# Lag between the FFN's products and its sums of squares: three groups of products instead of two

**Profiler page.** How to read it: one execution, slowest core, us unless ns; L and a number is a source line. 1 busy time by engine, 2 the same in 40 slices (tenths; PEclk the granted TensorE clock), 3 DMA queues, 4 the chain that set the end, 5 groups by cost and what they waited for, 6 DMA issues and landing times.

```text
span 1905.8 us, 28108 instructions; the slowest of 8 cores (1888.0 to 1905.8 us)
## 1 busy us (share of the span) xinstructions
PE 1641.1 (86%) x8432; PEld 764.8 (40%) x8432; DVE 1016.0 (53%) x1793; ACT 797.1 (42%) x1405; POOL 642.6 (34%) x672
## 2 busy tenths in 40 slices
PE   5899899986888878887887999879986999879994
PEld 2454445443333334333433444424443444434442
DVE  1675424446654555555564644844565544844665
ACT  3562225134432332323345554434543554544553
POOL 0000000011564654635451343443334443443334
PEclk9899999997999989998999999989998999989997
DMA  7572101035654564655656200320005000330004
GB/s 222 179 243 67 67 1 40 28 86 155 205 169 135 177 192 130 195 146 177 202 175 208 91 1 1 128 94 1 1 23 199 1 1 1 110 111 1 1 23 154
DMA packets 70319, 197.27 MB, mean 104 GB/s; under 512 B 14112, under 2 KB 14112, under 8 KB 70176
## 3 DMA queue, kind: packets, MB, share of 16 engines
q1 hardware_dynamic: 35808, 98.17, 16.0%
q0 software_dynamic: 29760, 80.54, 13.9%
q10 hardware_dynamic: 4608, 16.78, 2.8%
HBM read 141.67 MB, written 54.53 MB: 103 GB/s over the span
## 4 chain that ended last, share of the span: by engine, by line
PE 55%; DVE 20%; issue 10%; DMA 6%; POOL 4%; ACT 3%; DVEq 1%; ACTq 0%; SPq 0%; POOLq 0%
PE PQf L614 11%; PE AV L638 7%; PE PQf L698 7%; PE PQf L605 6%; PE AV L573 5%; PE PQf L721 5%; PE AV L698 3%; DVE yA L944 3%; PE AV L721 2%; DVE bn L778 2%; DVE xr L935 2%; DVE bn L779 2%; DVE xr L944 2%; DMA sct<-scT 2%; PE AV L680 2%
## 5 line engine op out<-in xcount | busy, mean ns | idle before, releaser
L614 PE MATMUL PQf<-RK,qT 128*128 128x512 bf16 (+3 forms) x1152 | 275.1, 385 | 95.5 <-DVE tw L899 52.6
L638 PE MATMUL AV<-RK,ptr 128*128 128x512 bf16 x1056 | 256.7, 385 | 8.8 <-ACT xr L1131 7.0
L847 DVE TENSOR_SCALAR_CACHE_REDUCE SR<-PQf 128x512 f32<-128x512 f32 (+1 forms) x144 | 93.1, 647 | 227.3 <-PE PQf L614 184.3
L1120 ACT COPY ptr<-PT 128x512 bf16<-128x512 bf16 (+1 forms) x144 | 78.7, 546 | 305.3 <-PE PT L627 305.1
L614 PEld LDWEIGHTS PQf<-RK,qT 128*128 128x128 bf16 x1152 | 110.5, 102 | 234.4 <-issue 140.7
L476 POOL TENSOR_TENSOR gTA<-yA 128x512 bf16<-128x512 f32 x96 | 100.5, 1049 | 230.2 <-ACT yA L1098 230.1
L416 POOL DMA_DIRECT2D qwt<-qwT x48 | 28.8, 600 | 423.7 <-PE AV L638 396.1
L476 POOL TENSOR_TENSOR gTB<-xr 128x512 bf16<-128x512 f32 x96 | 114.6, 1200 | 112.5 <-DVE xr L935 112.5
L638 PEld LDWEIGHTS AV<-RK,ptr 128*128 128x128 bf16 x1056 | 99.1, 100 | 105.1 <-issue 16.4
L698 PE MATMUL PQf<-hTbA,RK 128*128 128x512 bf16 x512 | 129.8, 402 | 4.4 <-ACT hTfB L1183 4.4
L448 POOL TENSOR_TENSOR tw<-tw,sct 128x512 f32<-128x512 f32 x96 | 123.2, 1283 | 15.6 <-DMA sct<-scT 13.5
(11 more groups left out here) (174 smaller groups left out, 2913.2 us busy)
## 6 DMA issues: line engine op xcount, KB each, us to landing
qwt<-qwT POOLq DMA_DIRECT2D x48, 512.0 KB, 4.3
sct<-scT POOLq DMA_DIRECT2D x96, 256.0 KB, 4.8
xr<-x ACTq DMA_DIRECT2D x32, 512.0 KB, 5.1
xr<-x SPq DMA_DIRECT2D x32, 512.0 KB, 6.8
x2s<-xr SPq DMA_DIRECT2D x32, 512.0 KB, 5.7
wfs<-wst POOLq DMA_DIRECT2D x48, 256.0 KB, 4.1
RK<-wfs SPq DMA_DIRECT2D x6, 2048.0 KB, 16.5
h0s<-x2nT SPq DMA_DIRECT2D x32, 256.0 KB, 4.8
```

The lines of the kernel that those rows point to most:

```text
L614: mm = t.matmul(bank[:, 0:w * 128], lhsT=qT[:, m * 512 + (i % 4) * 128:m * 512 + (i % 4 + 1) * 128], rhs=RK[c][:, m * 512:m * 512 + w * 12 ...
L638: mm = t.matmul(AV[n % 2][:, h * 512:(h + 1) * 512], lhsT=ptr[:, (k % 2) * 512 + b * 128:(k % 2) * 512 + (b + 1) * 128], rhs=val(c, b, h), ...
L847: v.tensor_scalar(out=SR[:, (s % 9) * 512:(s % 9) * 512 + w * 128], in0=PQ[u % 2][:, 0:w * 128], scalar1=0.0, scalar2=-3.0e38, op0=ALU.add ...
```

**Starting point.**

| | us |
|---|---|
| median of 3 runs (lowest, highest) | 1990.96 (1910.36, 2010.34) |
| the profiled execution, its own time | 1907.32 |
| its span, slowest core (core 5) | 1905.8 |
| TensorE busy (share of the span) | 1641.1 (86%) |
| VectorE / ScalarE / GpSimd busy | 1016.0 / 797.1 / 642.6 |
| TensorE's mean granted clock, core 5 | 0.951 |

**Reference program.**

```python
# x: (8, 4096, 1024) float32
x = x + layernorm(attention(layernorm(x)) @ Wo)     # causal
x = x + layernorm(ffn(layernorm(x)))

def ffn(h):                                         # six 1024 x 1024 matrices, dequantized, + LoRA
    for blk in range(3):
        y = linear(h, 2 * blk)
        y = (y - mean(y)) * rsqrt(mean((y - mean(y))**2) + EPS) * gamma[blk] + beta[blk]
        y = gelu(y)
        h = linear(y, 2 * blk + 1) + h
    return h
```

**Modification.** A constant `LS` sets after how many further products a sum is run: three, where two was written. In the first matrix the sum m - 3 follows product m, and the three sums left over at the end of a group follow the products 0, 1 and 2 of the next call; in `last` they follow the half row tiles (0, 0), (0, 1) and (1, 0).

```diff
+LS = 3
@@ lin1
-                        if m < 2 and before is not None:
-                            variance(*before, 6 + m)
-                        if m >= 2:
-                            variance(g, b, e, m - 2)
+                        if m < LS and before is not None:
+                            variance(*before, NJ - LS + m)
+                        if m >= LS:
+                            variance(g, b, e, m - LS)
@@ last
-                            if ss == 0 and before is not None:
-                                variance(*before, 6 + h)
+                            if 2 * ss + h < LS and before is not None:
+                                variance(*before, NJ - LS + 2 * ss + h)
```

**Forecast.** The prediction took TensorE to be busy almost all the time in the FFN stage. Later starts of e=1's second matrix (16 us) and four last blocks (12 us) made 28 us, 1.4%: forecast 2018 us, range 1925 to 2045 us.

**After the run.** The edit cost 1.7% of the run time.

| | before | after |
|---|---|---|
| median, us (lowest, highest; 4 runs each) | 1950.66 (1899.57, 2010.34) | 1938.66 (1933.74, 2069.03) |
| the profiled execution, its own time, us | 1907.32 | 1940.82 |
| its span, us (slowest core) | 1905.8 (core 5) | 1939.3 (core 1) |
| TensorE busy, us | 1641.1 | 1663.2 |

The ratio of after to before is 1.0168, with a 95% interval of 1.0087 to 1.025: the change made the kernel slower, by 0.9 to 2.5%. The medians go the other way only because two executions of before and one of after were disturbed (in that of after one die's cores had a lower granted clock), and the ratio leaves those out.

A forecast was written before the change was run, and what follows sets the result against it.

The forecast's parts named there:

- The step from the sum to the time and the call: Whole kernel: 28 us, 1.4%, gives 2018 us; same within 2% likeliest, chance 0.65, slower 0.30.
- the second term: Four last blocks of the FFN: the sum falls into the second row tile, 3 us each, 12 us together.
- VectorE's program order would pass the delay on: VectorE in the FFN: first two scalings stand before take 2, so takes and squares also slip by 1.94 us.
- little of the 18.0 us of waits for squares would come back: TensorE, group e=1: it will still wait, for squares or a free accumulation bank; little of 18.0 us returns.
- The first term: Second matrix of e=1 starts about 2 us later, in 8 blocks: 16 us.
- nothing is given back: FFN total: the 28 us of loss stands with no gain set against it.
- The strongest way to the other side: FFN: VectorE catches up, both groups lose only their waits, 18 us go, time 1973 us; chance of faster 0.05.

**Why the prediction was right in its main mechanism and wrong in its call.**

The cause of the loss is where the last of the eight sums of a group runs, not how far the others lag behind their products. The change moves both with one constant, and two runs tell them apart. With three products of lag, but the last sum kept where it had been, the kernel took 0.992 of the time before (0.9889 to 0.9952); with two products of lag and only the last sum moved one product later it took 1.0199 (1.0167 to 1.0231), against 1.0168 (1.0087 to 1.025) for the change. In the FFN's eight first and second blocks (two in each of its four passes) these are 60.3, 64.9 and 63.65 us a block, against 61.4 before. The last sum releases a chain (reciprocal deviation, scaling on VectorE, GELU, second matrix). That chain was what ended last before the change too: in each of these eight blocks the second matrix of e=1, the second 512 rows of a pass, waited for its last GELU, 4.0 us in all.

Two steps of the prediction failed.

- The step from the sum to the time and the call. The prediction added up 28 us, 1.4%, with nothing on the other side of it, called that "same within 2% as likeliest" and put it on the median of three executions, 1990.96 us: 2018 us. All its rows came from an execution of 1907.32 us. The sum on that gives 1935 us, and 1938.66 was measured. It took the 100 us between the three times for noise on the sum, but the ratio moved clear of 1. That 1938.66 us lies in the stated 1925 to 2045 us is owed to the width of that range.
- The reason of the second term. The four third blocks, where the second matrix runs by row tiles, were put at 3 us each because the last sum of e=1 falls into the second row tile. They lost 11.6 us, but that 12 us met this is luck. On the slowest core they took 53.4, 57.9, 53.4 and 53.4 us before and 55.3, 60.6, 56.8 and 57.0 after. With lag three for e=1 alone they took 53.6, 57.6, 53.6 and 55.2: the later sum alone cost 0.2 us or nothing in three of four. TensorE has five half row tiles of e=0 left to run behind that sum, 11.53 us without a wait in the third pass after the change (1659.33 to 1670.86), and the chain ends under them. With lag three for e=0, the first 512 rows, alone they took 55.1, 59.7, 55.1 and 55.1, 7.0 us of the 11.6; with only the last sums of both groups later they took 55.3, 60.4, 55.3 and 55.2, hardly more. In the third and the fourth pass after the change a slowed product came on top: 56.8 and 57.0 us where the first pass took 55.3 (last section).

What held:

- That VectorE's program order would pass the delay on was right. The prediction said that the scalings stand before the next bias addition (take 2), so that takes, squares and the chain slip by the 1.94 us of one product with its sum. The scaling started 5.82 us into the group before and 7.76 after, take 2 7.03 and 8.97, and VectorE was idle for 3.06 us in place of 1.13, though product 2 had ended. The Trainium skill ("PSUM — Partial Sum Buffer", section "Engine vs sequencer instructions") says that the queues of ScalarE, VectorE and GpSimd are strictly first in, first out; the trace agrees, with those 3.06 us.
- That little of the 18.0 us of waits for squares would come back was right, with the waits renamed. TensorE's waits for the squares of e=1 fell from 24.6 us (whole FFN) to 1.3. In their place came 14.5 us for banks that VectorE's takes had not emptied, 10.1 us for banks that its updates had not emptied, and 5.7 us for the GELU of e=0.
- The first term, about 2 us for each of 8 blocks because the second matrix of e=1 starts later, held: 16 us, measured 18.1. With lag three for e=1 alone the second matrix of e=0, which runs until that start, took 2.0 us more; with lag three for e=0 alone it took no more than before.
- That nothing is given back held as far as can be seen: the joins between passes took 3.4 us less, which is no more than cores differ by. With lag three for e=0 alone they gave back 14.5 us, because TensorE can run one product more before the first square of the pass is missing.
- The strongest way to the other side, 18 us gained because VectorE catches up, did not come, as the scalings that VectorE must do first start later. The run that kept the last sum in place gained 15 us (1894.98 against 1910.12), but more of it in the joins (10.5 us) than in the first and second blocks (6.7 us).

Open remains what lengthened the third block of the second pass by 2.7 us, and why the profiled execution was 5.0 us late ahead of the second matrix of the FFN's first block.

**What to carry to other kernels.**

When a reduction runs some steps behind its producer, the inner lag and the place of its last step are two settings: lag the inner steps as far as the producers need, but run the last one as soon as it can, two in a row if need be, because it releases the next chain. Before adding slack for a late engine, ask what made it late; if it waits in its program order for the very result that the slack postpones, the slack is eaten, here one for one (1.94 us). Add a sum to the time of the execution from which its rows were read, and if it is clear of noise call its sign. A term that meets its number can still have the wrong reason; a run that moves one of its causes alone shows it.

**What the runs showed of the hardware.**

In the third block of the third pass after the change TensorE waited for VectorE several times, and the next product then ran at half speed. TensorE in order of time:

```profile
1655.90 0.27 PE L755 MATMUL PTf<-ident,loA 128*128 128x128 bf16 x1 [1.17 <-DVE loA L964]
1656.13 3.36 PE L744 MATMUL PQf<-RK,gTA 128*128 128x512 bf16 x8
1659.33 0.38 PE L681 MATMUL AV<-gTB,onesm 128*128 128x512 bf16 x1
...
1670.86 1.89 PE L744 MATMUL PQf<-RK,gTB 128*128 128x512 bf16 x8
```

And the same stretch by windows (length; busy time and count of TensorE, its weight loads, VectorE, ScalarE and GpSimd; granted clock; DMA share; GB/s):

```profile
1656.13:1659.40 3.27, 3.27 (x10) 1.23 (x10) 1.66 (x4) 0.00 (x0) 0.00 (x0) 0.54 0.00 0
1660.00:1662.00 2.00, 2.00 (x17) 1.05 (x14) 0.45 (x1) 1.89 (x3) 0.00 (x0) 1.00 0.03 8
```

The granted clock was 0.54, near the 1.2 GHz level, for one product, and back at 1.00 (2.4 GHz) from 1660 on. The product took 3.20 us from its start to the next sum, where 1.73 is usual, and it stood ahead of the group's last sum, so that sum came 1.5 us later. In the third block of the first pass such a product came one earlier:

```profile
1205.23 3.56 PE L744 MATMUL AV<-RK,gTA 128*128 128x512 bf16 x8
1208.62 0.38 PE L681 MATMUL AV<-gTB,onesm 128*128 128x512 bf16 x1
...
1210.04 0.22 PE L755 MATMUL AV<-ident,loA 128*128 128x128 bf16 x1 [0.65 <-DVE loA L964]
1210.28 1.89 PE L744 MATMUL PTf<-RK,gTA 128*128 128x512 bf16 x8
1212.00 0.38 PE L681 MATMUL AV<-gTB,onesm 128*128 128x512 bf16 x1
```

There TensorE still waited for VectorE afterwards, and the block took 55.3 us in place of 56.8. So a slow product cost time only where no later wait took it up. That the short waits brought the clock down is not shown: before the change the same stretch (1622 to 1632 us) had waits of 0.60 to 1.20 us, and the granted clock was 1.00 from 1622 to 1636.
